# The LoRA and router columns joined to the base weights', 2184 columns in five chunks in place of four and a stage

## The chip, the cores and the metric

One core of one Trainium2 chip runs the whole kernel in a single launch. The metric is the device time of one execution in microseconds (us), the median of several runs.

## The reference, cut to what matters

A layer with 2 x 128 = 256 tokens of 2048 features: a quantised matmul with a context, attention with 32 heads, and at last a feed-forward step with a LoRA mixture of experts. The change lies in that last step:

```python
logits = x_flat @ W_router.T                      # 8 columns
probs = jax.nn.softmax(logits, axis=-1)
topk_probs, topk_idx = jax.lax.top_k(probs, 2)
topk_probs = topk_probs / jnp.sum(topk_probs, axis=-1, keepdims=True)
combine = jnp.einsum('nk,nke->ne', topk_probs, one_hot(topk_idx, 8))
h = jnp.einsum('nd,erd->ner', x_flat, A)          # 8 experts x 16 = 128 columns
hw = h * combine[:, :, None]
expert_out = jnp.einsum('ner,eor->no', hw, B) * 2.0
out = x_flat @ W_base.T + b_base + expert_out     # 2048 columns
```

`x_flat` is the layernorm of the residual x, and the result is added to x.

## The kernel before, in words

The layer runs stage by stage: context, qkv with attention, output projection (chunks OW0 to OW0 + 3), and then the part that matters here. All projections are float32 products made of two rounded parts: the high part of an operand and what is left of it (hi and lo), in three matmuls per tile of 128 rows: hi by hi, hi by lo, lo by hi.

**Chunks and pieces.** A weight matrix is worked off in chunks of 512 columns (COLS), a chunk in 4 pieces (PIECES) of 4 k tiles (KP). A piece is 128 partitions x 2048 elements. For each piece in order: SP loads it into `raw` in two DMAs (`weight_piece`, line 232) once the piece of the chunk before has been split; ScalarE copies it, rounded, to `w_hi` (`split`, line 398) once TensorE has used the piece of the chunk before; VectorE writes raw less hi to `w_lo` (`split`, line 696), which is a subtraction with two SBUF inputs; TensorE multiplies (`tokens_piece`, line 980), 12 matmuls a batch and piece, the tokens of xT stationary and the weights moving. There is one buffer per piece of `raw`, `w_hi` and `w_lo`. PSUM results go by turns to the bank pairs SET_A and SET_B.

**The order around the change** is written out by hand, one queue an engine. TensorE (from line 1177): chunk BASE0 for batch 0, with the 16 transposes of batch 1's xn after piece 2 (line 1183), then for batch 1; the stage LORA (line 1188); chunk 1 pieces 0 to 2; a wait for `hw_ready` and two transposes of h into bank 6 (line 1217); piece 3; the expert product of chunks 0 and 1 (`add_lora`, line 1205: hwT by the experts' B, 3 matmuls a batch); a wait until both updates of chunk 0 are done; chunk 2; chunk 3, batch by batch.

**The stage LORA.** The 136 columns of A and the router (AW) are split into hi and lo beside each other, 272 wide. For each k tile and batch there are 2 matmuls: hi tokens by 272 columns, lo tokens by the first 136, 64 in all, in banks 4 and 5. ScalarE copies the second half out (line 533), VectorE adds the first (line 868); this gives h and the logits.

VectorE (from line 843): the splits of BASE0 between layernorm and xT steps; the experts' B; 4 splits of LORA and 4 of chunk 1; then h, the router (lines 872 to 896, with ScalarE's exponential, line 537, and its table load), the first split of chunk 2 (line 898); a wait for the transposes, two steps that write hwT hi and lo (lines 901, 903), and then:

```python
904:            split(LORA + 2, 1)
905:            split(LORA + 2, 2)
...
914:            out_update(0, SET_B)
915:            split(LORA + 2, 3)
916:            out_update(1, SET_A)
```

`out_update` (line 907) adds the PSUM banks to x, batch by batch, and lets TensorE go on:

```python
1222:            add_lora(0, SET_B)
1223:            add_lora(1, SET_A)
1224:            pe.wait_ge(out_ready, 2)
1225:            base_chunk(2, SET_B)
```

GpSimd adds the base bias to x, chunk by chunk and batch by batch, 8 instructions of 512 columns with two SBUF inputs (line 315); it begins when the router's weights are applied to h (`hw_ready`). SP stores each chunk of x behind all its weight loads (line 272).

Of the kernel before, what the change touches and what calls it, by code (L numbers as in the profile page):

```python
# [42 lines left out]
LORA = BASE0 + 1  # L43


def perceiver_layer(nc, x_in, ctx_pieces, quant_in, qkv_pieces, qk_bias_in, v_bias_in, ow_pieces, ob_in,
# [7 lines left out]
    with ctx:  # L54
# [34 lines left out]
        h_part = soft[:, 0, :]  # L89
# [87 lines left out]
        h_part_ready = sem("h_part_ready")  # L177
# [28 lines left out]
        def _(sp):  # L206
# [54 lines left out]
            for j in range(PIECES):  # L261
                weight_piece(base_pieces, 0, BASE0, j)
            for j in range(PIECES):
                weight_piece(aw_pieces, 0, LORA, j)
            with sp.Fori(1, CH) as c:
                for j in range(PIECES):
                    weight_piece(base_pieces, c, c + LORA, j)

            for c in range(CH):
                for b in range(B):  # L270
                    sp.wait_ge(out_ready, 2 * c + b + 1)
                    sp.dma_start(out[b, :, c * COLS:(c + 1) * COLS], x[:, b, c * COLS:(c + 1) * COLS])\
                      .then_inc(stored, 16)
            sp.wait_ge(stored, 16 * CH * B)
# [44 lines left out]
        def _(act):  # L319
# [78 lines left out]
            def split(w, j, used=None, width=PIECE):  # L398

                act.wait_ge(weights_in[j], 32 * (w + 1))  # L400
                if used is not None:
                    act.wait_ge(w_used, used)
                if width == PIECE:
                    dst, src = w_hi[:, j, :], raw[:, j, :]
                else:
                    dst = w_hi[:, j, 0:2 * width].rearrange("p (k c) -> p k c", k=KP)[:, :, 0:AW]
                    src = raw[:, j, 0:width].rearrange("p (k c) -> p k c", k=KP)
                act.activation(dst, src, ACT.Copy).then_inc(w_hi_ready, 1)  # L408

            def split_next(w, j):  # L410

                split(w + 1, j, PIECES * w + j + 1)

# [101 lines left out]
            split_next(OW0 + 3, 0)  # L515
            split_next(OW0 + 3, 1)
            xT_round(8, 0)
            split_next(OW0 + 3, 2)
            split_next(OW0 + 3, 3)
# [26 lines left out]
        def _(dve):  # L546
# [149 lines left out]
            def split(w, j, width=PIECE):  # L696

                dve.wait_ge(w_hi_ready, PIECES * w + j + 1)
                if width == PIECE:
                    dst, src, hi = w_lo[:, j, :], raw[:, j, :], w_hi[:, j, :].bitcast(fp32)  # L700
                else:

                    both = w_hi[:, j, 0:2 * width].rearrange("p (k c) -> p k c", k=KP)
                    dst, hi = both[:, :, AW:2 * AW], both[:, :, 0:AW].bitcast(fp32)
                    src = raw[:, j, 0:width].rearrange("p (k c) -> p k c", k=KP)
                dve.tensor_tensor(dst, src, hi, ALU.subtract).then_inc(w_ready, 1)  # L706
# [136 lines left out]
            split(BASE0, 0)  # L843
            split(BASE0, 1)
# [5 lines left out]
            split(BASE0, 2)  # L850
# [3 lines left out]
            split(BASE0, 3)  # L854
# [5 lines left out]
            for j in range(PIECES):  # L860
                split(LORA, j, width=KP * AW)
            for j in range(PIECES):
# [35 lines left out]
            split(LORA + 2, 0)  # L898
# [5 lines left out]
            split(LORA + 2, 1)  # L904
            split(LORA + 2, 2)

            def out_update(c, bank):
                for b in range(B):
                    dve.wait_ge(bias_added, B + B * c + b + 1)
                    dve.wait_ge(out_summed, B * c + b + 1)  # L910
                    xc = x[:, b, c * COLS:(c + 1) * COLS]
                    dve.tensor_tensor(xc, xc, ps[:, bank + b, :], ALU.add).then_inc(out_ready, 1)

            out_update(0, SET_B)
            split(LORA + 2, 3)
            out_update(1, SET_A)
            for j in range(PIECES):
                split(LORA + 3, j)
            out_update(2, SET_B)
            out_update(3, SET_A)  # L920


        @block.tensor
        def _(pe):
# [55 lines left out]
            def tokens_piece(lhs_hi, lhs_lo, j, first_bank, batches, closes=True, products=ALL):  # L980

                for b in batches:
                    tok = slice(b * T, (b + 1) * T)
                    for k in range(KP):
                        kt = j * KP + k
                        cols = slice(k * COLS, (k + 1) * COLS)
                        for n in products:
                            a, w = ((lhs_hi, w_hi), (lhs_hi, w_lo), (lhs_lo, w_hi))[n]
                            ins = pe.matmul(ps[:, first_bank + b, :], a[:, kt, tok], w[:, j, cols],  # L989
# [189 lines left out]
            for j in range(PIECES):  # L1179
                piece_ready(BASE0, j)  # L1180
                tokens_piece(xT_hi, xT_lo, j, SET_B, (0,), closes=False)
# [6 lines left out]
            for j in range(PIECES):  # L1188
                piece_ready(LORA, j)
                for b in range(B):  # L1190
                    for k in range(KP):
                        kt = j * KP + k

                        for n, (a, width) in enumerate(((xT_hi, 2 * AW), (xT_lo, AW))):
                            ins = pe.matmul(ps[:, 4 + b, 0:width], a[:, kt, b * T:(b + 1) * T],  # L1195
                                            w_hi[:, j, k * 2 * AW:k * 2 * AW + width],
                                            start=kt == 0 and n == 0, stop=kt == KT - 1 and n == 1)
                ins.then_inc(w_used, 1)

            def base_chunk(c, bank, pieces=range(PIECES)):  # L1200
                for j in pieces:
                    piece_ready(LORA + c, j)
                    tokens_piece(xT_hi, xT_lo, j, bank, range(B), closes=False).then_inc(w_used, 1)

            def add_lora(c, bank, batches=range(B)):
                for b in batches:
                    tok = slice(b * T, (b + 1) * T)
                    for n, (a, w) in enumerate(((hwT_hi, expert_b_hi), (hwT_hi, expert_b_lo), (hwT_lo, expert_b_hi))):
                        ins = pe.matmul(ps[:, bank + b, :], a[:, tok], w[:, c * COLS:(c + 1) * COLS],  # L1209
                                        start=False, stop=n == 2)  # L1210
# [69 lines left out]
```

## Time and profile before

| What | Value |
|---|---|
| Time, median of 3 runs | 588.66 us (588.61 to 589.21) |
| The profiled execution's own time | 589.12 us |
| Its span | 587.3 us |
| TensorE matmul, busy | 550.8 us (94%), 2938 instructions |
| TensorE weight load, busy | 441.0 us (75%) |
| VectorE, busy | 337.1 us (57%) |
| ScalarE, busy | 269.4 us (46%) |
| GpSimd, busy | 40.1 us (7%) |

The span goes from the first to the last instruction that the profiler recorded in one execution. Weight loads overlap matmuls. A matmul's record is longer than the pitch at which matmuls follow each other, so lengths of a stream are taken from starts, or from the chain of waits. In the chain, a start is the end of what released the work, and can lie a tenth or two of a microsecond ahead of or behind the start in the engine's timeline. L12 is line 12 of the kernel; PE is TensorE, DVE VectorE, ACT ScalarE, POOL GpSimd, SP the queue of DMA issues.

### The profile page before, as it was taken

To read this page: it belongs to the slowest core of one execution; us is meant where nothing else is said; L and a number is where in the kernel's file an instruction comes from. 1 tells how busy PE (TensorE), PEld (TensorE's weight loads), DVE (VectorE), ACT (ScalarE), POOL (GpSimd) and SP (SyncE) were. 2 spreads that over 40 slices of the span, in tenths; PEclk is the share of its full clock that TensorE was granted. 3 is DMA by queue.
4 is the path that set the end of the run, shared out by engine and by line. 5 is a ranking of instruction groups with operands and counts; after the bars stand their busy time and mean duration, and the time that the engine had idled before them with its cause. 6 is when DMAs were issued, how large, how long until landed. Compare 5 with 4: busy or idle time off the path is not lost.

```text
span 587.3 us, 7743 instructions
## 1 busy us (share of the span) xinstructions
PE 550.8 (94%) x2938; PEld 441.0 (75%) x2938; DVE 337.1 (57%) x426; ACT 269.4 (46%) x331; POOL 40.1 (7%) x32
## 2 busy tenths in 40 slices
PE   0698787999999999999999999999999999999997
PEld 0243344888888888888888888888888888987885
DVE  4485667755766444664447644476095586587420
ACT  2695456434465343653435534345153263542310
POOL 5000000002500000000000000000000000019000
PEclk9999999999999999999999999999999999999999
DMA  8999998996664455544555445574259411967310
GB/s 330 421 420 422 422 419 345 321 343 207 211 216 148 151 195 177 193 144 159 189 179 187 143 166 191 176 252 144 73 184 311 149 39 42 319 251 249 110 37 36
DMA packets 55704, 127.30 MB, mean 217 GB/s; under 512 B 3712, under 2 KB 37504, under 8 KB 50816
## 3 DMA queue, kind: packets, MB, share of 16 engines
q1 hardware_dynamic: 55104, 122.78, 58.9%
q0 software_dynamic: 576, 4.19, 1.8%
q8 instruction: 16, 0.26, 0.2%
q14 instruction: 8, 0.07, 0.0%
HBM read 124.86 MB, written 2.10 MB: 216 GB/s over the span
## 4 chain that ended last, share of the span: by engine, by line
PE 84%; DMA 12%; DVE 2%; SPq 1%; ACT 1%; issue 0%; ACTq 0%; DVEq 0%
PE ps L989 44%; PE ps L1009 20%; PE ps L1019 10%; DMA ctx_raw<-ctx_pieces 8%; DMA raw<-qkv_pieces 4%; PE ps L934 2%; PE ps L1080 1%; PE ps L1103 1%; PE ps L1090 1%; PE ps L1195 1%; DVE rows L616 1%; PE ps L948 1%; PE ps L1209 1%; SPq L230 1%; SPq L211 0%
## 5 line engine op out<-in xcount | busy, mean ns | idle before, releaser
L706 DVE TENSOR_TENSOR w_lo<-raw,w_hi 128x2048 fp32r<-128x2048 f32 x80 | 190.1, 2384 | 121.4 <-ACT w_hi L408 121.2
L408 ACT ACTIVATE w_hi<-raw 128x2048 fp32r<-128x2048 f32 (+1 forms) x84 | 155.8, 1859 | 188.9 <-PE ps L989 118.4
L989 PE MATMUL ps<-w_hi,xT 128*128 128x512 f32 x512 | 158.8, 391 | 2.4 <-ACT w_hi L408 2.1
L1009 PE MATMUL ps<-xT,w_hi 128*128 128x512 f32 x512 | 124.0, 394 | 0.0
L989 PEld LDWEIGHTS ps<-w_hi,xT 128*128 128x128 f32 x512 | 95.8, 188 | 23.7 <-issue 1.8
L1009 PEld LDWEIGHTS ps<-xT,w_hi 128*128 128x128 f32 x512 | 93.9, 188 | 19.8 <-issue 0.5
L989 PE MATMUL ps<-w_lo,xT 128*128 128x512 f32 x256 | 97.7, 389 | 0.0
L1019 PEld LDWEIGHTS ps<-xT,w_lo 128*128 128x128 f32 x512 | 65.6, 191 | 2.5
L1019 PE MATMUL ps<-xT,w_lo 128*128 128x256 f32 x512 | 66.4, 283 | 0.0
L934 PE MATMUL ps<-rows,soft 128*128 128x512 f16 x128 | 50.2, 392 | 10.2 <-ACT rows L351 8.3
L989 PEld LDWEIGHTS ps<-w_lo,xT 128*128 128x128 f32 x256 | 48.1, 188 | 9.8
L989 PE MATMUL ps<-w_hi,attT_hi 128*128 128x512 f32 x128 | 50.5, 395 | 0.0
L934 PE MATMUL ps<-rows,ones_h 128*128 128x512 f16 x128 | 50.0, 391 | 0.0
L989 PE MATMUL ps<-w_hi,attT_lo 128*128 128x512 f32 x128 | 49.9, 390 | 0.0
L989 PE MATMUL ps<-w_lo,attT_hi 128*128 128x512 f32 x128 | 49.8, 389 | 0.0
L351 ACT ACTIVATE rows<-ctx_raw,quant,inv_s 128x2048 uint8<-128x2048 f32 x16 | 33.4, 2092 | 25.1 <-DMA ctx_raw<-ctx_pieces 21.1
L616 DVE TENSOR_SCALAR rows<-ctx_raw,inv_s,quant 128x2048 uint8<-128x2048 f32 x16 | 21.6, 1348 | 30.3 <-DMA ctx_raw<-ctx_pieces 23.4
L934 PEld LDWEIGHTS ps<-rows,soft 128*128 128x128 f16 x128 | 12.8, 100 | 30.6 <-issue 7.2
L733 DVE TENSOR_TENSOR group<-group,ps 128x512 f32<-128x512 f32 x16 | 11.0, 686 | 31.2 <-ACT group L422 31.2
L989 PEld LDWEIGHTS ps<-w_hi,attT_hi 128*128 128x128 f32 x128 | 24.0, 188 | 5.1 <-issue 0.2
L989 PEld LDWEIGHTS ps<-w_hi,attT_lo 128*128 128x128 f32 x128 | 24.0, 188 | 5.1
L989 PEld LDWEIGHTS ps<-w_lo,attT_hi 128*128 128x128 f32 x128 | 24.1, 188 | 4.8
(109 smaller groups left out, 373.9 us busy)
## 6 DMA issues: line engine op xcount, KB each, us to landing
raw<-qkv_pieces SPq DMA_DIRECT2D x96, 512.0 KB, 4.9
ctx_raw<-ctx_pieces SPq DMA_DIRECT2D x32, 1024.0 KB, 17.6
raw<-ow_pieces SPq DMA_DIRECT2D x32, 512.0 KB, 4.6
raw<-base_pieces SPq DMA_DIRECT2D x32, 512.0 KB, 5.3
x<-x_in SPq DMA_DIRECT2D x2, 1024.0 KB, 10.3
out<-x SPq DMA_DIRECT2D x8, 256.0 KB, 4.3
raw<-aw_pieces SPq DMA_DIRECT2D x8, 136.0 KB, 2.1
rows<-v_bias_in POOLq DMA_DIRECT2D x1, 1024.0 KB, 6.2
```

What stands on the lines that cost most here:

```text
L230: sp.dma_start(raw[:, j, part], source[c, j, :, part]).then_inc(weights_in[j], 16)
L351: act.activation(ctx_bytes[:, j, :, 0], ctx_raw[:, ctx_slot(c, j), :], ACT.Identity, scale=inv_s2[:, 0:1], bias=quant[:, 3:4]).then_inc(ct ...
L408: act.activation(dst, src, ACT.Copy).then_inc(w_hi_ready, 1)
L616: dve.tensor_scalar(ctx_bytes[:, j, :, 0], ctx_raw[:, ctx_slot(c, j), :], inv_s2[:, 0:1], quant[:, 3:4], ALU.mult, ALU.add).then_inc(ctx_o ...
L706: dve.tensor_tensor(dst, src, hi, ALU.subtract).then_inc(w_ready, 1)
L733: dve.tensor_tensor(part, part, ps[:, bank:bank + 2, COLS // 2:COLS], ALU.add).then_inc(qk_stored, 1)
L934: ins = pe.matmul(ps[:, bank, :], lhsT, moving, start=kt == 0, stop=kt == KT - 1)
L948: ins = pe.transpose(ps[:, 4 + i, t * P:(t + 1) * P], xn[:, kt * P:(kt + 1) * P], ident[:, :])
L989: ins = pe.matmul(ps[:, first_bank + b, :], a[:, kt, tok], w[:, j, cols], start=kt == 0 and n == 0, stop=closes and kt == KT - 1 and n == ...
L1009: pe.matmul(ps[:, (SET_B if pair else SET_A) + t, :], w_hi[:, i, cols], xT[:, kt, :, :].rearrange("p a n -> p (a n)"), start=kt == 0, stop ...
L1019: ins = pe.matmul(ps[:, (SET_B if pair else SET_A) + t, 0:B * T], w_lo[:, i, cols], xT_hi[:, kt, :], start=False, stop=kt == KT - 1, skip_ ...
L1080: ins = pe.matmul(ps[:, SCORES + odd, t * T:(t + 1) * T], qT[r, t, tok], kT[r, t, tok], start=True, stop=True)
```

## The change

The 136 columns of A and the router are put ahead of the base weights' 2048. The 2184 columns are worked off in five chunks: chunk 0 has the 136 and 304 base columns (440), chunks 1 to 4 have 436 base columns each. A piece is 4 x 440 = 1760 or 4 x 436 = 1744 elements. The host's layout stays as it is, so a piece is gathered from the old pieces by two DMAs: base columns 304 to 740, 740 to 1176 and 1176 to 1612 cross a border of the old chunks, and only the last chunk lies in one. The stage LORA with its 64 matmuls is gone, h is taken from chunk 0's own banks, and the splits, bias adds (10), updates (10) and stores (10) follow the new chunks.

```diff
+BASE_FIRST = 304
+BASE_NEXT = (D - BASE_FIRST) // 4
+BASE_CHUNKS = 5
+def base_columns(c):
+    return (BASE_FIRST + (c - 1) * BASE_NEXT, BASE_NEXT, 0) if c else (0, BASE_FIRST, AW)
+def base_width(c):
+    return sum(base_columns(c)[1:])
...
 # SP
+            def base_part(c, j, at, source, chunk, first, width, rows=slice(0, KP)):
+                place = raw[:, j, 0:KP * base_width(c)].rearrange("p (k n) -> p k n", k=KP)
+                taken = source[chunk, j, :, :].rearrange("p (k n) -> p k n", k=KP)
+                sp.dma_start(place[:, rows, at:at + width], taken[:, rows, first:first + width])\
+                  .then_inc(weights_in[j], 16)
+            def base_piece(c, j):
+                sp.wait_ge(w_ready, (BASE0 + c - 1) * PIECES + j + 1)
+                first, width, ahead = base_columns(c)
+                chunk, inside = first // COLS, first % COLS
+                if ahead:
+                    base_part(c, j, 0, aw_pieces, 0, 0, ahead)
+                    base_part(c, j, ahead, base_pieces, chunk, inside, width)
+                elif inside + width > COLS:
+                    here = COLS - inside
+                    base_part(c, j, 0, base_pieces, chunk, inside, here)
+                    base_part(c, j, here, base_pieces, chunk + 1, 0, width - here)
+                else:
...
 # GpSimd
-            for n in range(CH):
+            for c in range(BASE_CHUNKS):
+                first, width, _ = base_columns(c)
                 for b in range(B):
-                    xc = x[:, b, columns(n)]
-                    pool.tensor_tensor(xc, xc, rows[:, 0, columns(n)], ALU.add).then_inc(bias_added, 1)
+                    xc = x[:, b, first:first + width]
+                    pool.tensor_tensor(xc, xc, rows[:, 0, first:first + width], ALU.add).then_inc(bias_added, 1)
...
 # ScalarE
             for j in range(PIECES):
-                split(LORA, j, PIECES * BASE0 + j + 1, width=KP * AW)
-            for j in range(PIECES):
-                split_next(LORA, j)
-
-            act.wait_ge(w_used, PIECES * (LORA + 1))
-            for b in range(B):
-                act.activation(h_part[:, b * AW:(b + 1) * AW], ps[:, 4 + b, AW:2 * AW], ACT.Copy)\
-                   .then_inc(h_part_ready, 1)
+                split_base(1, j)
...
-            for w in (LORA + 1, LORA + 2):
+            for c in range(2, BASE_CHUNKS):
                 for j in range(PIECES):
-                    split_next(w, j)
+                    split_base(c, j)
...
 # VectorE
-            for j in range(PIECES):
-                split(LORA, j, width=KP * AW)
-            for j in range(PIECES):
-                split(LORA + 1, j)
+            for j in range(PIECES - 1):
+                split_base(1, j)
+            dve.wait_ge(w_used, PIECES * (BASE0 + 1))
             for b in range(B):
-                dve.wait_ge(h_part_ready, b + 1)
-                dve.tensor_tensor(h[:, b * AW:(b + 1) * AW], ps[:, 4 + b, 0:AW], h_part[:, b * AW:(b + 1) * AW],
-                                  ALU.add).then_inc(h_ready, 1)
+                dve.tensor_copy(h[:, b * AW:(b + 1) * AW], ps[:, SET_B + b, 0:AW]).then_inc(h_ready, 1)
...
-            split(LORA + 2, 0)
+            split_base(1, 3)
             dve.wait_ge(hw_turned, 1)
             dve.tensor_copy(hwT_hi, ps[:, 6, 0:B * T]).then_inc(hwT_ready, 1)
             dve.wait_ge(hwT_ready, 1)
             dve.tensor_tensor(hwT_lo, ps[:, 6, 0:B * T], hwT_hi.bitcast(fp32), ALU.subtract).then_inc(hwT_ready, 1)
-            split(LORA + 2, 1)
-            split(LORA + 2, 2)
+            for j in range(PIECES - 1):
+                split_base(2, j)
...
             out_update(0, SET_B)
-            split(LORA + 2, 3)
+            split_base(2, 3)
             out_update(1, SET_A)
             for j in range(PIECES):
-                split(LORA + 3, j)
+                split_base(3, j)
             out_update(2, SET_B)
+            for j in range(PIECES):
+                split_base(4, j)
             out_update(3, SET_A)
+            out_update(4, SET_B)
...
 # TensorE
-                tokens_piece(xT_hi, xT_lo, j, SET_B, (1,), closes=False).then_inc(w_used, 1)
-            for j in range(PIECES):
-                piece_ready(LORA, j)
-                for b in range(B):
-                    for k in range(KP):
-                        kt = j * KP + k
-                        for n, (a, width) in enumerate(((xT_hi, 2 * AW), (xT_lo, AW))):
-                            ins = pe.matmul(ps[:, 4 + b, 0:width], a[:, kt, b * T:(b + 1) * T],
...
-                ins.then_inc(w_used, 1)
+                tokens_piece(xT_hi, xT_lo, j, SET_B, (1,), width=base_width(0)).then_inc(w_used, 1)
...
             pe.wait_ge(out_ready, 4)
+            base_chunk(3, SET_A)
+            add_lora(3, SET_A)
+            pe.wait_ge(out_ready, 6)
             for b in range(B):
                 for j in range(PIECES):
-                    piece_ready(LORA + 3, j)
-                    tokens_piece(xT_hi, xT_lo, j, SET_A, (b,), closes=False)
-                add_lora(3, SET_A, (b,))
+                    piece_ready(BASE0 + 4, j)
+                    tokens_piece(xT_hi, xT_lo, j, SET_B, (b,), closes=False, width=base_width(4))
+                add_lora(4, SET_B, (b,))
```

## Rows read from the trace of the kernel before

**Rows 1.** The page's chain that ended last, shares of the span

```profile
PE 84%; DMA 12%; DVE 2%; SPq 1%; ACT 1%; issue 0%; ACTq 0%; DVEq 0%
```

**Rows 2.** The chain in order of time: start us, length us, line, number

```profile
489.13 1.75 PE ps L948 x16
...
490.88 13.62 PE ps L989 x60
...
504.50 7.52 PE ps L1195 x64
...
512.01 16.40 PE ps L989 x72
...
528.63 5.49 PE ps L989 x24
...
560.54 10.88 PE ps L989 x48
...
582.98 0.69 PE ps L1209 x3
```

**Rows 3.** TensorE's timeline at chunk 2; in brackets idle time before

```profile
537.08 0.50 PE L989 MATMUL ps<-w_hi,xT 128*128 128x512 f32 x1 [0.24 <-DVE x L912]
```

**Rows 4.** The chain in the qkv stage: 16 matmuls of 256 columns

```profile
361.50 1.91 PE ps L1019 x16
```

**Rows 5.** VectorE's timeline from the splits to the first update

```profile
497.12 0.73 DVE L706 TENSOR_TENSOR w_hi<-raw,w_hi 128x544 fp32r<-128x544 f32 x1 [1.33 <-ACT w_hi L408]
...
517.28 0.50 DVE L868 TENSOR_TENSOR soft<-ps,soft 128x136 f32<-128x136 f32 x2
...
518.69 0.16 DVE L879 RECIPROCAL route_inv<-route_sum 128x1 f32<-128x1 f32 x1 [0.27 <-ACT route_exp L537]
...
525.69 2.29 DVE L706 TENSOR_TENSOR w_lo<-raw,w_hi 128x2048 fp32r<-128x2048 f32 x1
...
528.67 0.42 DVE L901 CAST attT_lo<-ps 128x256 fp32r<-128x256 f32 x1 [0.69 <-PE ps L1217]
...
529.47 3.06 DVE L706 TENSOR_TENSOR w_lo<-raw,w_hi 128x2048 fp32r<-128x2048 f32 x1
...
532.46 3.37 DVE L706 TENSOR_TENSOR w_lo<-raw,w_hi 128x2048 fp32r<-128x2048 f32 x1
...
535.75 1.27 DVE L912 TENSOR_TENSOR x<-x,ps 128x512 f32<-128x512 f32 x2
```

**Rows 6.** GpSimd's adds: timeline, and line 302 (duration ns min/median/max)

```profile
525.96 3.17 POOL L315 TENSOR_TENSOR x<-x,rows 128x512 f32<-128x512 f32 x1 [138.50 <-DVE soft L896]
...
529.09 1.29 POOL L315 TENSOR_TENSOR x<-x,rows 128x512 f32<-128x512 f32 x1
...
L302 POOL TENSOR_TENSOR x<-x,rows x2: 4622/5643/6664, 142.5 to 147.1; 128x2048 f32<-128x2048 f32 x2
```

**Rows 7.** ScalarE's timeline: narrow and wide split, table load, exponential

```profile
504.59 0.66 ACT L408 ACTIVATE w_hi<-raw 128x544 fp32r<-128x544 f32 x1 [2.06 <-PE ps L989]
...
510.57 1.92 ACT L408 ACTIVATE w_hi<-raw 128x2048 fp32r<-128x2048 f32 x1 [0.33 <-DMA raw<-base_pieces]
...
515.40 1.28 ACT L537 ACT_TABLE_LOAD   x1
...
518.20 0.30 ACT L537 ACTIVATE route_exp<-soft,route_max 128x8 f32<-128x8 f32 x1 [1.52 <-DVE route_max L873]
```

**Rows 8.** The page's DMA issues: KB each, median us to landing

```profile
raw<-base_pieces SPq DMA_DIRECT2D x32, 512.0 KB, 5.3
```

**Rows 9.** TensorE's timeline in the context stage

```profile
22.35 0.61 PE L934 MATMUL ps<-rows,soft 128*128 128x512 f16 x1 [1.18 <-ACT soft L340]
...
27.02 0.63 PE L934 MATMUL ps<-rows,ones_h 128*128 128x512 f16 x1
...
27.44 0.46 PE L934 MATMUL ps<-rows,soft 128*128 128x512 f16 x1
...
55.94 0.38 PE L934 MATMUL ps<-rows,soft 128*128 128x512 f16 x1 [2.14 <-ACT rows L351]
```

More of the change, by code:

```diff
@@ L260, in _ @@
                     weight_piece(ow_pieces, c, c + OW0, j)
-            for j in range(PIECES):
-                weight_piece(base_pieces, 0, BASE0, j)
-            for j in range(PIECES):
-                weight_piece(aw_pieces, 0, LORA, j)
-            with sp.Fori(1, CH) as c:
+            def base_part(c, j, at, source, chunk, first, width, rows=slice(0, KP)):
[15 more added lines that the diff above has]
+                else:
+                    base_part(c, j, 0, base_pieces, chunk, inside, width, slice(0, KP // 2))
+                    base_part(c, j, 0, base_pieces, chunk, inside, width, slice(KP // 2, KP))
+            for c in range(BASE_CHUNKS):
                 for j in range(PIECES):
-                    weight_piece(base_pieces, c, c + LORA, j)
-            for c in range(CH):
+                    base_piece(c, j)
+            for c in range(BASE_CHUNKS):
+                first, width, _ = base_columns(c)
                 for b in range(B):
                     sp.wait_ge(out_ready, 2 * c + b + 1)
-                    sp.dma_start(out[b, :, c * COLS:(c + 1) * COLS], x[:, b, c * COLS:(c + 1) * COLS])\
-                      .then_inc(stored, 16)
-            sp.wait_ge(stored, 16 * CH * B)
+                    sp.dma_start(out[b, :, first:first + width], x[:, b, first:first + width]).then_inc(stored, 16)
+            sp.wait_ge(stored, 16 * BASE_CHUNKS * B)
         @block.gpsimd
@@ L311, in _ @@
             pool.wait_ge(hw_ready, B)
-            for n in range(CH):
+            for c in range(BASE_CHUNKS):
+                first, width, _ = base_columns(c)
                 for b in range(B):
-                    xc = x[:, b, columns(n)]
-                    pool.tensor_tensor(xc, xc, rows[:, 0, columns(n)], ALU.add).then_inc(bias_added, 1)
+                    xc = x[:, b, first:first + width]
+                    pool.tensor_tensor(xc, xc, rows[:, 0, first:first + width], ALU.add).then_inc(bias_added, 1)
         @block.scalar
@@ L402, in split, with split_base @@
                     act.wait_ge(w_used, used)
[L403 to L408, printed above, removed]
+                act.activation(w_hi[:, j, 0:width], raw[:, j, 0:width], ACT.Copy).then_inc(w_hi_ready, 1)
             def split_next(w, j):
                 split(w + 1, j, PIECES * w + j + 1)
+            def split_base(c, j):
+                w = BASE0 + c
+                split(w, j, PIECES * (w - 1) + j + 1, KP * base_width(c))
             def store_part(which, g, w, pair, guard=None):
@@ L514, in _ @@
             ln_root(5, 0)
-            split_next(OW0 + 3, 0)
-            split_next(OW0 + 3, 1)
+            split_base(0, 0)
+            split_base(0, 1)
             xT_round(8, 0)
-            split_next(OW0 + 3, 2)
-            split_next(OW0 + 3, 3)
+            split_base(0, 2)
+            split_base(0, 3)
             ln_root(6, 1)
@@ L698, in split, with split_base @@
                 dve.wait_ge(w_hi_ready, PIECES * w + j + 1)
[L699 to L706, printed above, removed]
+                dve.tensor_tensor(w_lo[:, j, 0:width], raw[:, j, 0:width], w_hi[:, j, 0:width].bitcast(fp32),
+                                  ALU.subtract).then_inc(w_ready, 1)
+            def split_base(c, j):
+                split(BASE0 + c, j, KP * base_width(c))
             x1_update(1, CH - 1)
@@ L842, in _ @@
             normalise(0)
-            split(BASE0, 0)
-            split(BASE0, 1)
+            split_base(0, 0)
+            split_base(0, 1)
             xT_rest(8, 0)
@@ L849, in _ @@
             ln_start(6, 1)
-            split(BASE0, 2)
+            split_base(0, 2)
             ln_finish(6, 1)
@@ L853, in _ @@
             normalise(1)
-            split(BASE0, 3)
+            split_base(0, 3)
             xT_rest(12, 1)
@@ L910, in out_update @@
                     dve.wait_ge(out_summed, B * c + b + 1)
-                    xc = x[:, b, c * COLS:(c + 1) * COLS]
-                    dve.tensor_tensor(xc, xc, ps[:, bank + b, :], ALU.add).then_inc(out_ready, 1)
+                    first, width, ahead = base_columns(c)
+                    xc = x[:, b, first:first + width]
+                    dve.tensor_tensor(xc, xc, ps[:, bank + b, ahead:ahead + width], ALU.add).then_inc(out_ready, 1)
             out_update(0, SET_B)
-            split(LORA + 2, 3)
+            split_base(2, 3)
             out_update(1, SET_A)
             for j in range(PIECES):
-                split(LORA + 3, j)
+                split_base(3, j)
             out_update(2, SET_B)
+            for j in range(PIECES):
+                split_base(4, j)
             out_update(3, SET_A)
+            out_update(4, SET_B)
         @block.tensor
@@ L1180, in _ @@
                 piece_ready(BASE0, j)
-                tokens_piece(xT_hi, xT_lo, j, SET_B, (0,), closes=False)
+                tokens_piece(xT_hi, xT_lo, j, SET_B, (0,), width=base_width(0))
                 if j == 2:
@@ L1185, in _ @@
             for j in range(PIECES):
-                tokens_piece(xT_hi, xT_lo, j, SET_B, (1,), closes=False).then_inc(w_used, 1)
-            for j in range(PIECES):
-                piece_ready(LORA, j)
-                for b in range(B):
-                    for k in range(KP):
-                        kt = j * KP + k
-                        for n, (a, width) in enumerate(((xT_hi, 2 * AW), (xT_lo, AW))):
-                            ins = pe.matmul(ps[:, 4 + b, 0:width], a[:, kt, b * T:(b + 1) * T],
-                                            w_hi[:, j, k * 2 * AW:k * 2 * AW + width],
-                                            start=kt == 0 and n == 0, stop=kt == KT - 1 and n == 1)
-                ins.then_inc(w_used, 1)
+                tokens_piece(xT_hi, xT_lo, j, SET_B, (1,), width=base_width(0)).then_inc(w_used, 1)
             def base_chunk(c, bank, pieces=range(PIECES)):
                 for j in pieces:
-                    piece_ready(LORA + c, j)
-                    tokens_piece(xT_hi, xT_lo, j, bank, range(B), closes=False).then_inc(w_used, 1)
+                    piece_ready(BASE0 + c, j)
+                    tokens_piece(xT_hi, xT_lo, j, bank, range(B), closes=False, width=base_width(c))\
+                        .then_inc(w_used, 1)
             def add_lora(c, bank, batches=range(B)):
@@ L1208, in add_lora @@
                     for n, (a, w) in enumerate(((hwT_hi, expert_b_hi), (hwT_hi, expert_b_lo), (hwT_lo, expert_b_hi))):
-                        ins = pe.matmul(ps[:, bank + b, :], a[:, tok], w[:, c * COLS:(c + 1) * COLS],
-                                        start=False, stop=n == 2)
+                        first, width, ahead = base_columns(c)
+                        ins = pe.matmul(ps[:, bank + b, ahead:ahead + width], a[:, tok], w[:, first:first + width],
+                                        start=False, stop=n == 2, skip_group_check=not c)
                     ins.then_inc(out_summed, 1)
```

10 lines of the change are left out of this document (3 added, 7 removed).

## The prediction

> **What bounds the kernel now.** I read the chain of waits first. TensorE holds 84% of it and DMA 12% [rows 1]; the DMA share is that of the context and of the qkv weights, stages that the change does not touch. So I read the chain in order of time from the first matmul of the base projection on [rows 2]. It is TensorE without a break: 60 matmuls, the 64 of the LoRA and router stage (line 1195), 72, then 24, with one interruption, in which TensorE waits for VectorE before it starts again at 537.08. TensorE's own timeline puts only 0.24 us of idleness there [rows 3]. From 480.97 (489.13 less 36 matmuls) to 583.67 TensorE is never idle for longer. So two things count: how long TensorE's stream is, and whether another engine makes it wait.
>
> **The stream.** A matmul of 512 columns follows the one before after 10.88 / 48 = 0.2267 us [rows 2], one of 256 after 1.91 / 16 = 0.1194 us [rows 4]. The line through both is 0.0121 us plus 0.419 ns a column: 0.1948 us at 436 columns, 0.1965 at 440, 0.1395 at 304. No row has those widths, but they lie between two that are measured; were the time in proportion to 512 columns it would be 0.1930 at 436, and 480 matmuls would be 0.9 us shorter, and this is the low end of this term. The high end is small too, as the line rests on two rows of the same kind of matmul.
> The columns do not change in number: 136 x 3 = 408 a tile and batch either way. Removed are 64 matmuls and 7.52 us [rows 2]. The base projection has 384 matmuls of 512 (87.05 us) and gets 96 of 440 and 384 of 436 (18.86 + 74.80 = 93.66 us). Adding the expert product takes 24 x 0.2267 = 5.44 us and will take 6 x 0.1395 + 24 x 0.1948 = 5.51 us. Sum: 93.66 + 5.51 - 87.05 - 5.44 - 7.52 = -0.84 us. The gain comes from the narrow matmuls of the old stage, which pay for 235 ns per pair of 272 and 136 columns, where the line without its fixed part would give 171.
> The Trainium skill (TensorE: Matmul & The Clock Gate, section "Back-to-back issue gap") gives N / 2.4 + 2.5 ns a matmul. By it the old stage would be only 5.6 us, the 32 more matmuls would cost 0.08 us, and this term would be no gain at all; the 7.52 us of the row decide against it.
>
> **The vector engine's order.** This is where I expect the time to go. Chunk 2 reuses the banks of chunk 0, so TensorE waits at line 1224 for out_update(0), and VectorE works its queue in order. Before, two splits (lines 904, 905) stood between the hwT steps and that update. Now there are three, those of pieces 0 to 2 of chunk 2: the split that used to come before hwT is now the last one of chunk 1. They start when hwT is done, and at that time GpSimd is busy with the bias adds.
> Prices. A split of 2048 elements takes 2.29 us, one of 544 takes 0.73 [rows 5], so 1.97 us at 1744. But while GpSimd adds, the same split took 3.06 and 3.37 us [rows 5], and GpSimd's add of 512 columns, 1.29 us alone, took 3.17 when a split was running [rows 6]: each waits until the other's instruction has ended, and they take turns. Split, add, split came out at 535.83 - 532.53 = 3.30 us a round, that is 2.29 + 1.29 less 0.28. The updates of x from PSUM show no such lengthening: 1.27 us for two [rows 5].
> The Trainium skill (SBUF — State Buffer, section "Who interferes with whom") has the rule: a VectorE instruction with two SBUF inputs and a GpSimd one that reads SBUF exclude each other for a whole instruction; the trace agrees, with 3.30 us a round.
> GpSimd's adds: 2048 columns took 4.62 us at the least, 512 take 1.29 [rows 6], so 0.84 at 304 and 1.13 at 436. A round is then 1.97 + 1.13 - 0.28 = 2.82 us.
>
> **The timetable after the change,** in this execution's times. Chunk 0, batch 0: 36 matmuls from 480.97 to 488.04, transposes 1.75 us, 60 matmuls to 501.58 (504.50 before). ScalarE reacts 0.11 us after its matmul, as 504.48 to 504.59, and splits piece (1,3) in 1.67 us (1.92 for 2048 elements, 0.66 for 544) [rows 7]; the table load of 1.28 us behind it [rows 7] ends at 504.67, after VectorE's maxima are ready (about 503.9: the split of piece (1,2) ends at 503.05, and 517.28 to 518.20 is 0.92 us [rows 5, 7]). From the exponential to VectorE's reciprocal is 0.49 us, from there to the end of the router's steps 7.00 us [rows 5, 7]: 512.16. The split of piece (1,3) runs to 514.13. TensorE needs it at 515.90, so the router is hidden with 1.8 us to spare.
> TensorE: 72 matmuls, 14.03 + 0.08 us, to 515.69; transposes to 515.90; 24 matmuls, 5.49 - 24 x 0.0319 = 4.72, to 520.62; twelve adds, 2.01 us, to 522.63.
> VectorE: hwT begins 0.25 us after the transposes are reached and takes 0.80 us, as 528.41 to 528.67 to 529.47 [rows 5]; the first of the three splits is issued at 516.74. GpSimd, held until 514.13, has ended its two adds of 304 columns at 514.84 and 515.64 and the third, of 436, at 516.73 (a held add ended 0.14 us short of the sum, 527.98 + 1.29 against 529.13, and the next began 0.04 us before that end), and issues the fourth at 516.69. If GpSimd goes first, its add ends at 517.82, the splits end at 519.65, 522.48 and 525.30. The update of chunk 0 and TensorE's restart took 1.25 us after the last split (535.83 to 537.08) and now, with 304 columns twice, 0.82: chunk 2 starts at 526.12, after 3.5 us of idleness. If VectorE goes first, everything is 0.95 us earlier, 525.17, idle 2.5 us. 0.05 us between the two issues is less than I can know.
> The rest: before 204 matmuls from 537.08 to 583.67, 46.59 us; now 306, 46.59 + 102 x 0.2267 - 306 x 0.0319 = 59.95 us. TensorE ends at 586.07 or 585.12. The last update is 76 columns narrower (0.09 us less), so the 3.66 us from there to the span's end become 3.57. Span 589.64 or 588.69 against 587.33: +2.3 or +1.35 us. On the median of the runs, 588.66 (the profiled execution itself took 589.12), that is 591.0 or 590.0. I take the middle, 590.5.
>
> **What I cost at nothing.** The weight DMAs: 40 before and after, but in rows of 304 to 1744 bytes. They landed in 5.3 us in the median with long rows [rows 8]; each new piece has over 12 us from its buffer's release to ScalarE's need, but for piece (2,3) with 6.6 us, and VectorE reaches that one only after 526. If the cover fell, a landing would have to take twice as long. The two more stores lie beside chunks 3 and 4. The copy of h from PSUM in place of ScalarE's and VectorE's pair is off the path, covered by the 1.8 us. In chunk 0 piece 2 is split at 484.8 for a use at 485.7, and xT is complete at 491.6 for a use at 492.2; those margins of 0.9 and 0.5 us are the next to fail. Of the added waits, VectorE's for the end of chunk 0 has h and the whole router queued behind it, but VectorE comes to it at 503.05, after the split of piece (1,2), and the 501.58 is past; TensorE's for the update of chunk 2 comes 40 us into the rest, some 16 us after that update.
>
> **The rivals.**
> No port collision: if the three splits ran at 1.97 us, with the 0.07 us overlap that consecutive ones show, they would end at about 522.4, the stall would be 0.7 us and the span 586.8: 588.1 us. Against it stand the 3.06 and 3.37 us.
> No stall, the other side: VectorE gets to out_update(0) before TensorE has finished its adds, which needs the third split to end by 521.8. TensorE then ends at 582.2, span 585.8: 587.2 us. It would need the collision gone and the splits begun 0.6 us sooner. For it: the splits are 15% shorter.
> The clock falls: at the start matmuls of 512 columns followed each other at 0.42 us (the 1.2 GHz level), as from 27.02 to 27.44, and this lasted 5.1 us from 22.35 on; the longest pause later, 2.14 us, left the matmul behind it at 0.38 us, the 2.4 GHz level [rows 9]. A pause of 3.5 us is longer than any here. If the clock fell, it would cost half of some 5 us: 593 us.
> The merged columns bring nothing: if narrower matmuls kept the pitch of wide ones by even 5 ns more than the line, 480 of them would add 2.4 us, about 592.9. The 256-column row speaks against it.
>
> **How the numbers follow.** The collision with three splits has 0.70, shared about evenly by its two orders; no collision 0.12; no stall 0.08; the clock 0.06; dear columns 0.04. 0.2% (1.2 us), about what a measurement of this kernel can tell from no change, puts the border at 589.84, close above which lies the earlier order, so nearly half of that order counts as no change, with most of the no-collision case. Slower 0.61, same 0.28, faster 0.11. The range 588.0 to 592.0 takes in both orders, 0.9 us for each unknown, and the no-collision case; it leaves out no stall and most of the last two.
>
> **What would show it.** Right: L1195 gone, a 436-column pitch of 0.195 us, an idle of 2.5 to 3.5 us on TensorE ahead of chunk 2 released by the update of x, three splits near 2.8 us ahead of it, adds on GpSimd in turn with them. Wrong: TensorE idle under 1 us there, splits at 1.97 us, or a pitch above 0.200.

## The result and the profile after

The changed kernel takes 594.42 us (median of 6 runs, 592.86 to 595.56), the kernel before 588.63 beside it. The ratio is 1.0098, 95% interval 1.0087 to 1.0108: slower by 1.0%. The changed kernel's runs lie 2.7 us apart, those of before 0.8.

| What | After |
|---|---|
| The profiled execution's own time | 595.56 us |
| Its span | 593.8 us |
| TensorE matmul, busy | 553.8 us (93%), 2976 instructions |
| VectorE, busy | 338.5 us (57%) |
| GpSimd, busy | 40.7 us (7%) |

The chain of waits in order of time (start us, length us, line, number), against [rows 2]; line 1007 is now the matmuls of the token products and 1217 the expert product:

```profile
488.13 1.75 PE ps L966 x16
489.87 26.23 PE ps L1007 x132
...
516.32 4.76 PE ps L1007 x24
521.08 2.05 PE ps L1217 x12
...
525.50 0.85 DVE x L927 x2
...
526.39 21.94 PE ps L1007 x96
...
549.52 18.90 PE ps L1007 x96
...
579.72 9.44 PE ps L1007 x48
589.16 0.61 PE ps L1217 x3
```

The LoRA stage is gone: no line stands for the 7.52 us of [rows 2]. TensorE ends its adds at 521.08 + 2.05 = 523.13 and goes on at 526.39; the 3.3 us between are not TensorE's. TensorE's timeline at that place, against [rows 3]:

```profile
526.39 0.73 PE L1007 MATMUL ps<-w_hi,xT 128*128 128x436 f32 x1 [3.28 <-DVE x L927]
...
527.28 0.93 PE L1007 MATMUL ps<-w_hi,xT 128*128 128x436 f32 x2
528.01 0.57 PE L1007 MATMUL ps<-w_lo,xT 128*128 128x436 f32 x1
...
532.37 0.42 PE L1007 MATMUL ps<-w_lo,xT 128*128 128x436 f32 x1
532.63 0.56 PE L1007 MATMUL ps<-w_hi,xT 128*128 128x436 f32 x2
```

Two things are to be seen. TensorE was idle for 3.28 us, released by the update of x. And the matmuls behind it follow each other at 0.363 us (527.28 to 528.01 is two of them), until 532.37; from 532.63 on at 0.197. 436 columns in 0.363 us is the 1.2 GHz level. The stretches of time (busy us and number for each engine, granted clock, DMA share, GB/s) say the same by the clock:

```profile
526.30:532.60 6.30, 6.21 (x17) 5.71 (x18) 3.12 (x4) 0.00 (x0) 5.21 (x4) 0.51 1.00 331
532.60:545.20 12.60, 12.60 (x65) 12.01 (x65) 3.95 (x2) 4.82 (x3) 0.00 (x0) 1.00 0.33 102
```

Half of some 6 us is what was lost: chunk 2 took 21.94 us and chunk 3, the same work, 18.90. VectorE's timeline ahead of the release, against [rows 5]:

```profile
512.47 1.97 DVE L720 TENSOR_TENSOR w_lo<-raw,w_hi 128x1744 fp32r<-128x1744 f32 x1
...
517.15 2.81 DVE L720 TENSOR_TENSOR w_lo<-raw,w_hi 128x1744 fp32r<-128x1744 f32 x1
...
519.88 2.89 DVE L720 TENSOR_TENSOR w_lo<-raw,w_hi 128x1744 fp32r<-128x1744 f32 x1
...
522.70 2.88 DVE L720 TENSOR_TENSOR w_lo<-raw,w_hi 128x1744 fp32r<-128x1744 f32 x1
...
525.50 0.46 DVE L927 TENSOR_TENSOR x<-x,ps 128x304 f32<-128x304 f32 x1
```

Alone, the split of piece (1,3) takes 1.97 us; the three behind the hwT steps take 2.81, 2.89 and 2.88. GpSimd's adds at the same time, against [rows 6]:

```profile
515.91 1.13 POOL L343 TENSOR_TENSOR x<-x,rows 128x436 f32<-128x436 f32 x1
...
518.08 2.87 POOL L343 TENSOR_TENSOR x<-x,rows 128x436 f32<-128x436 f32 x1
...
520.91 2.83 POOL L343 TENSOR_TENSOR x<-x,rows 128x436 f32<-128x436 f32 x1
```

One add of 436 columns is 1.13 us alone and 2.87 or 2.83 when it waits for a split: the two engines take turns, a round of 2.8 us.

### The profile page after: what moved, and what is told of

Same layout as the page of the kernel before. It is cut to its first block, busy times and chain, and to the rows that moved or that the text cites. A ratio compares the mean times of both kernels' runs of the same rounds, so it can differ in the third digit from the quotient of the medians.

```text
span 593.8 us, 7759 instructions
## 1 busy us (share of the span) xinstructions
PE 553.8 (93%) x2976; PEld 454.6 (77%) x2976; DVE 338.5 (57%) x428; ACT 269.4 (45%) x329; POOL 40.7 (7%) x34
## 4 chain that ended last, share of the span: by engine, by line
PE 83%; DMA 12%; DVE 1%; SPq 1%; ACT 1%; issue 1%; ACTq 0%; DVEq 0%
PE ps L1007 45%; PE ps L1027 20%; PE ps L1037 10%; DMA ctx_raw<-ctx_pieces 8%; DMA raw<-qkv_pieces 4%; PE ps L952 2%; PE ps L1098 1%; PE ps L1121 1%; PE ps L1108 1%; PE ps L1217 1%; DVE rows L637 1%; PE ps L966 1%; SPq L240 1%; SPq L221 0%; ACT soft L368 0%
## 5 line engine op out<-in xcount | busy, mean ns | idle before, releaser
L720 DVE TENSOR_TENSOR w_lo<-raw,w_hi 128x2048 fp32r<-128x2048 f32 (+2 forms) x84 | 194.0, 2316 | 133.6 <-ACT w_hi L431 133.4
L431 ACT ACTIVATE w_hi<-raw 128x2048 fp32r<-128x2048 f32 (+2 forms) x84 | 155.9, 1859 | 200.1 <-PE ps L1007 131.7
L1007 PE MATMUL ps<-w_hi,xT 128*128 128x512 f32 (+2 forms) x576 | 171.4, 378 | 5.4 <-DVE x L927 3.3
L1007 PEld LDWEIGHTS ps<-w_hi,xT 128*128 128x128 f32 x576 | 109.4, 191 | 20.3 <-DVE x L927 3.7
L1007 PE MATMUL ps<-w_lo,xT 128*128 128x512 f32 (+2 forms) x288 | 106.4, 376 | 0.0
L1007 PEld LDWEIGHTS ps<-w_lo,xT 128*128 128x128 f32 x288 | 54.9, 191 | 6.6
```

Source lines behind the costliest of these rows:

```text
L431: act.activation(w_hi[:, j, 0:width], raw[:, j, 0:width], ACT.Copy).then_inc(w_hi_ready, 1)
L720: dve.tensor_tensor(w_lo[:, j, 0:width], raw[:, j, 0:width], w_hi[:, j, 0:width].bitcast(fp32), ALU.subtract).then_inc(w_ready, 1)
L1007: ins = pe.matmul(ps[:, first_bank + b, 0:width], a[:, kt, tok], w[:, j, cols], start=kt == 0 and n == 0, stop=closes and kt == KT - 1 and ...
```

## The experiments

Two explanations were set against each other. Theory A: the loss is TensorE's wait for `out_update(0)`, made of three splits in turn with GpSimd's adds, and the low clock behind it. Theory B: the narrower chunks make the stream slower, by their pitch, their DMA rows or their number.

**1. The update behind one split.** The changed kernel, VectorE's order alone:

```diff
-            for j in range(PIECES - 1):
-                split_base(2, j)
+            split_base(2, 0)
...
             out_update(0, SET_B)
-            split_base(2, 3)
+            for j in range(1, PIECES):
+                split_base(2, j)
```

> Theory A (the loss is TensorE's wait for out_update(0), stretched by three splits that take turns with GpSimd's adds, and the clock that falls behind that wait): the update now stands behind one split, so it ends at about 522.6 in the changed kernel's own times, before TensorE ends its adds at 523.1. Idle time ahead of chunk 2 below 0.2 us (3.28 before), the second and third split later but ready in time, granted clock 1.000, time 588.5 to 589.5 us. Theory B (the new widths, short DMA rows or more instructions make the stream itself slower, and the wait only hides it): the wait goes but another stall takes its place, time 592 us or more.

Measured 589.07 us (588.76 to 589.48) against 588.55 of before on the same chip, ratio 1.0009 [1.0000, 1.0018]. The chain:

```profile
521.10 2.03 PE ps L1218 x12
523.14 18.90 PE ps L1008 x96
...
582.86 0.61 PE ps L1218 x3
```

No wait, and chunk 2 takes 18.90 us. Of the 5.8 us, 5.3 are undone by the place of one update. Theory B can hold for 0.5 us at most.

**2. The adds behind the splits.**

```diff
             for c in range(BASE_CHUNKS):
+                if c == 1:
+                    pool.wait_ge(w_ready, PIECES * (BASE0 + 2) + 3)
```

> GpSimd's adds from chunk 1 on wait until the three splits are done; order and widths stay. Theory A: the three splits take 1.97 us each in place of 2.81 to 2.89, the last ends at 522.9, idle time ahead of chunk 2 0.5 to 0.9 us, clock 1.000, time 589.3 to 590.3 us. If the collision is not what lengthens them, the splits stay near 2.85 us and the time near 594.4. Theory B: 592 or more.

Measured 589.98 us (589.62 to 590.69), ratio 1.0023 [1.0014, 1.0033]. VectorE's three splits, and TensorE's first matmul of chunk 2:

```profile
517.52 5.74 DVE L722 TENSOR_TENSOR w_lo<-raw,w_hi 128x1744 fp32r<-128x1744 f32 x3
...
524.07 0.46 PE L1009 MATMUL ps<-w_hi,xT 128*128 128x436 f32 x1 [0.59 <-DVE x L929]
```

Three splits in 5.74 us, 1.9 each, where they took 8.42; idle 0.59 us. The order is that of the changed kernel, so the turns with GpSimd alone carry the idle time from 0.6 to 3.3 us. This execution's mean clock, 0.995, comes mostly of a stretch in the context stage and not of chunk 2, which ran at 1.00:

```profile
57.00:61.00 4.00, 4.00 (x13) 1.47 (x11) 2.90 (x7) 2.19 (x2) 0.00 (x0) 0.57 1.01 422
524.00:543.00 19.00, 18.93 (x96) 18.06 (x97) 9.94 (x7) 4.99 (x3) 11.53 (x8) 1.00 0.73 236
```

The dip in the DMA-bound context stage comes about 1 us after TensorE has started again from a pause of 2.14 us; experiment 8 shows it closer. Means of 0.996 are listed for executions of the kernel before too, of which no trace was kept. So the mean clock of an execution is no measure of chunk 2; the stretch is.

**3. Filler matmuls in the wait.**

```diff
             add_lora(1, SET_A)
+            for n in range(14):
+                pe.matmul(ps[:, 5, :], xT_hi[:, n, 0:T], xT[:, n, :, :].rearrange("p a n -> p (a n)"),
+                          start=True, stop=True)
             pe.wait_ge(out_ready, 2)
```

> 14 matmuls of 512 columns into an unused bank fill TensorE's wait (14 x 0.2267 = 3.2 us); their results are not read. Theory A with the clock as a second part of the loss: chunk 2 still starts at 526.3 to 526.7, but its first matmuls follow each other at 0.197 us in place of 0.363, chunk 2 takes 18.9 us in place of 21.9, granted clock 1.000, time 591.5 to 592.5 us with a spread as small as that of the kernel before. If the low clock comes of something else than the idle time: 594 us or more, spread as wide as before.

Measured 592.76 us (592.42 to 592.82), ratio 1.0072 [1.0058, 1.0086]. The chain at chunk 2:

```profile
526.38 19.19 PE ps L1007 x96
```

Chunk 2 starts where it did, 526.38, and takes 19.19 us in place of 21.94. 1.7 us of the median and nearly all of the spread are gone with the idle time, though the wait itself is as long. The 0.29 us above 18.90 are a slower start behind a wait, as in experiments 2 and 8 (19.16). So the low clock is a second loss, and it comes of the idleness, not of what follows it.

**4. The kernel before with three splits.**

```diff
-            split(LORA + 2, 0)
...
-            split(LORA + 2, 1)
-            split(LORA + 2, 2)
+            for j in range(3):
+                split(LORA + 2, j)
```

> The kernel before with its four chunks of 512 and its LoRA stage, only the first split of chunk 2 moved behind the hwT steps, so that three stand ahead of out_update(0). Theory A: third split ends at about 539.1, idle time ahead of chunk 2 3.4 to 3.7 us (0.24 before), then a low clock for a part of chunk 2; time 592.3 to 595.5 us. Theory B (the new widths are to blame): 588.6 to 589.2 us.

Measured 593.51 us (593.27 to 594.50), ratio 1.0092 [1.0077, 1.0108]. VectorE's splits, TensorE's first matmul of chunk 2 and the clock of the stretches from there:

```profile
529.48 8.95 DVE L706 TENSOR_TENSOR w_lo<-raw,w_hi 128x2048 fp32r<-128x2048 f32 x3
...
539.68 0.68 PE L988 MATMUL ps<-w_hi,xT 128*128 128x512 f32 x1 [2.83 <-DVE x L911]
...
539.60:543.40 3.80, 3.72 (x9) 2.95 (x10) 3.80 (x3) 0.00 (x0) 3.80 (x2) 0.55 0.84 287
543.40:563.30 19.90, 19.90 (x89) 16.46 (x88) 7.61 (x5) 5.75 (x3) 0.69 (x1) 1.00 0.35 107
```

No column was moved, and the same loss is there: 2.83 us idle (I had said 3.4 to 3.7; the splits took 8.95 us, not 9.6), then the low level for most of 3.8 us, by which chunk 2 took 23.65 us. Theory B falls for all but the 0.5 us.

**5 to 7. What a matmul costs by its width.** In the order of experiment 1, only the columns of TensorE's matmuls in chunks 1 to 4 differ, or the distance at which tiles are read (the edit of experiment 5; the others put other pairs into `TRY`). These kernels leave columns of the layer out or take columns of a neighbouring tile, so only their pitch means something:

```diff
+TRY = {1: (440, 436), 2: (448, 436), 3: (480, 436), 4: (432, 436)}
...
-                        cols = slice(k * width, (k + 1) * width)
+                        cols = slice(k * pitch, k * pitch + width)
```

> The order of the run with the update behind one split, but TensorE's matmuls of chunks 1, 2, 3 and 4 (expert product too) are 440, 448, 480 and 432 columns wide in place of 436; so columns are taken that belong to the next tile or left out, and only the pitch from one matmul to the next is asked for. If a fixed part and a price per column are all there is (the line of the prediction): 0.1965, 0.1998, 0.2132 and 0.1931 us. If the line bends between 256 and 512 columns, as 0.1967 at 436 says: each about 0.002 us above, 0.198 to 0.199, 0.202, 0.215 and 0.195. If 440 is a dear width by itself (chunk 0 took 0.2008): chunk 1 at 0.2008, and 448 nearer the line.

> The same with 400, 384, 320 and 256 columns in chunks 1 to 4; the columns beyond are left out. By the line through 256 and 512: 0.1797, 0.1730, 0.1462 and 0.1194 us. If 256-column matmuls that read hi and lo of the features (the row the line rests on) are cheaper than those of the token products, 256 here costs 0.121 to 0.123 and all the others lie on N / 2.4 plus 0.0135 to 0.015 us: 0.181, 0.174, 0.147. Splits may begin to be late for the narrow chunks; the pitch is read inside pieces.

> The same with 436 columns in all of chunks 1 to 4, but read at distances of 436, 448, 512 and 440 columns from tile to tile (from the third on other columns than the right ones are read). If the start address of the moving rows costs something: chunk 2 and 3 (448, 512: multiples of 256 bytes) are cheaper than chunks 1 and 4, 0.1948 against 0.1967 us. If not: 0.1967 in all four within 0.0005.

One execution each: 592.04, 572.39 and 590.37 us. The chains: 448 columns (96 matmuls), 480 (96), 432 (48); then 400 (24), 384 (96), 320 (96), 256 (48); then 436 columns at distances of 448, 512 and 440:

```profile
523.33 19.42 PE ps L1009 x96
...
543.98 21.05 PE ps L1009 x96
...
566.34 9.35 PE ps L1009 x48
```

```profile
515.16 4.35 PE ps L1009 x24
...
521.44 16.76 PE ps L1009 x96
...
539.26 14.13 PE ps L1009 x96
...
560.29 5.66 PE ps L1009 x48
```

```profile
523.06 18.99 PE ps L1009 x96
...
543.25 18.99 PE ps L1009 x96
...
563.43 9.52 PE ps L1009 x48
```

| Columns | 256 | 320 | 384 | 432 | 436 | 440 | 448 | 480 | 512 |
|---|---|---|---|---|---|---|---|---|---|
| Pitch, us | 0.1179 | 0.1472 | 0.1746 | 0.1948 | 0.1967 | 0.2008 | 0.2023 | 0.2193 | 0.2267 |
| Beyond N / 2.4 GHz, ns | 11.2 | 13.9 | 14.6 | 14.8 | 15.0 | 17.5 | 15.6 | 19.3 | 13.4 |

(436 from 9.44 / 48 in experiment 1, 440 from chunk 0, where 132 matmuls in 26.23 us less 72 at 0.1969 leave 60 at 0.2008; 440 in chunk 1 of experiment 5 gave (26.40 - 12.05) / 72 = 0.1993.) So pitch is not a line in the columns: from 320 to 480 it lies above the line of the prediction. The row of 256 columns on which that line rested, 0.1194, was of another product; here 256 took 0.1179. 512 is the cheapest width beyond N / 2.4 after 256, and 480 the dearest. The distance between tiles doesn't help: 0.1978, 0.1978 and 0.1983 us against 0.1969 (chunks 2 and 3) and 0.1967 to 0.1977 (the two batches of chunk 4) at a distance of 436. That is neither of the two outcomes that I had written down. Each width that was tried here stands on one execution, and differences below some 0.001 us are within what batches of the same kernel show.

**8. The update behind two splits,** as experiment 1 with `split_base(2, 0)` and `split_base(2, 1)` ahead.

> The changed kernel with out_update(0) behind two splits in place of three. Theory A: second split ends at 522.7, updates at 523.5, idle time ahead of chunk 2 0.3 to 0.6 us, clock level kept behind it, time 589.3 to 589.9 us. Were the loss not from the number of splits ahead of the update, it stays at 592 or more.

Measured 589.85 us (589.45 to 590.40), ratio 1.0018 [1.0009, 1.0027].

```profile
523.49 0.46 PE L1008 MATMUL ps<-w_hi,xT 128*128 128x436 f32 x1 [0.47 <-DVE x L927]
523.78 0.36 PE L1008 MATMUL ps<-w_lo,xT 128*128 128x436 f32 x1
523.98 0.57 PE L1008 MATMUL ps<-w_hi,xT 128*128 128x436 f32 x2
```

Idle 0.47 us, and 0.20 us from matmul to matmul behind it: no low clock after this short pause. One, two and three splits give 589.07, 589.85 and 594.42.

The same trace shows the clock fall in the context stage. TensorE's timeline there, and the stretch that follows:

```profile
55.64 0.38 PE L953 MATMUL ps<-rows,soft 128*128 128x512 f16 x1 [2.13 <-ACT rows L379]
...
56.70:60.00 3.30, 3.30 (x9) 1.17 (x8) 2.36 (x5) 2.19 (x2) 0.00 (x0) 0.50 0.99 412
```

Behind a pause of 2.13 us the clock was low, from about 0.9 us after the restart on. It is the pause of [rows 9], which had left the clock of the kernel before high. Of the twelve traces kept, eight show it high behind a pause of 1.81 to 2.15 us at this place, and four (experiments 2, 5, 8 and 10, pauses of 2.13 or 2.14 us) show it at 0.50 for 3.4 us. In those four TensorE had also paused for 0.56 to 0.70 us some 6 us earlier; in the other eight for 0.40 us at the most. Whether that decides was not tried. So the length of the last pause alone does not tell whether the clock falls.

**9. The kernel before with its update behind one split.**

```diff
             split(LORA + 2, 1)
-            split(LORA + 2, 2)
...
             out_update(0, SET_B)
+            split(LORA + 2, 2)
             split(LORA + 2, 3)
```

> The kernel before (four chunks, LoRA stage) with out_update(0) put between the two splits that stand ahead of it. Theory A: the updates wait for TensorE's expert product, end at about 536.3 and TensorE goes on at 536.9 without idle time (0.24 before) and without the slower first matmuls of a restart (0.34 us in chunk 2): 0.3 to 0.6 us off, 588.0 to 588.3. If the order ahead of the update was no bound here: 588.5 to 588.8.

Measured 588.49 us against 588.51, ratio 0.9995 [0.9986, 1.0004]. The chain:

```profile
534.10 2.72 PE ps L1209 x12
536.82 21.76 PE ps L989 x96
...
582.38 0.69 PE ps L1209 x3
```

and chunk 2 of the kernel before:

```profile
537.08 22.10 PE ps L989 x96
```

The wait is gone, chunk 2 takes 21.76 us in place of 22.10, and TensorE ends at 583.07 in place of 583.67. Yet the medians are the same, where I had expected 0.3 us or more. The single times tell more: of the 20 executions of the kernel before, 12 took at most 588.55 us and 8 took 588.79 to 589.38; of the 11 of this kernel none took more than 588.61. The profiled execution of the kernel before, at 589.12, is of the slower sort. So the short wait ahead of chunk 2 seems to be in some executions of the kernel before and not in most; no trace of one without it was kept, so this is not shown. No kernel here has a median clearly below that of the kernel before.

**10. Long DMA rows.** As experiment 1, with the weights laid out by the host in the new chunks, both DMAs of a piece being halves of its row:

```diff
+                width = KP * base_width(c) // 2
+                source = base_pieces[c - 1, j] if c else aw_pieces[0, j]
+                for h in range(2):
+                    part = slice(h * width, (h + 1) * width)
+                    sp.dma_start(raw[:, j, part], source[:, part]).then_inc(weights_in[j], 16)
```

> The changed kernel with the update behind one split, and the weights laid out by the host in the new chunks, so that each DMA has rows of 3488 or 3520 bytes in place of 304 to 1744. Theory: rows cost nothing, as every piece is in long before ScalarE needs it: landing falls, time 588.8 to 589.3 us like the run with short rows (589.07). If short rows do cost (the end of the span, where the stores follow, or the pitch of the matmuls beside them): 588.5 or less.

Measured 588.99 us (588.75 to 589.47), against 589.07 with short rows. The page's DMA issues (KB each, median us to landing) of the changed kernel (experiment 1 has the same 4.6), then of this one:

```profile
raw<-base_pieces SPq DMA_DIRECT2D x8, 436.0 KB, 4.6
```

```profile
raw<-base_pieces SPq DMA_DIRECT2D x32, 436.0 KB, 3.9
```

Landing falls from 4.6 to 3.9 us and nothing follows from it.

## Why the prediction was wrong

**The sign and the place were right.** TensorE waits ahead of chunk 2 for `out_update(0)`, behind three splits in turn with GpSimd's adds (experiments 1, 2 and 4). I had two orders, idle 2.5 or 3.5 us, too close to call; it was the one with GpSimd ahead: the split issued at 517.15 took 2.81 us, as it waited for an add that ended at about 518.1. Chunk 2 started at 526.39, against 526.12, after 3.28 us. The round of 2.82 us was measured as 2.8. The router was hidden, as said, its last product ready before TensorE asked.

**The step that failed is the clock.** I made it a rival with a chance of 0.06, on the grounds that a pause of 2.14 us had left it high [rows 9], and put nothing of it into the sum, though the sum itself came to a pause of 3.5 us, longer than any in the trace. It fell for chunk 2 behind the 3.28 us here and the 2.83 us of experiment 4, and not behind 0.47 or 0.59. Nor were the grounds sound: the very pause of 2.14 us has the low level behind it in four of twelve traces (experiment 8). Its price is the difference to experiment 3: 1.7 us in the median, 2.75 us in the profiled execution (21.94 less 19.19). It carries the spread of 2.7 us: the fastest execution, 592.86 us at a mean clock of 0.999, is next to experiment 3's 592.76, and the two slowest, 595.49 and 595.56, have means of 0.994. My 2.5 us for it was of the right size. Without it the time would be 592.8, still above my 591.0 for that order and above the range's 592.0, so three smaller terms had to miss as well.

**The second miss is the stream: -0.84 us forecast, a gain that is not there.** The removed stage and the pitch of 512 columns were right, but 436 columns cost 0.1967 us, not 0.1948, and 440 cost 0.2008, not 0.1965: 384 x 0.0019 + 96 x 0.0043 = 1.1 us. With that, 32 more matmuls eat all that the narrow matmuls of the LoRA stage had wasted. The new columns with no stall (experiment 1) end their last add at 583.47, the old ones with no stall (experiment 9) at 583.07: the stream is 0.4 us longer, not 0.84 shorter. The rival of dear columns had this mechanism at 5 ns a matmul and a chance of 0.04; it was 1.9 and 4.3 ns. By the Trainium skill's N / 2.4 + 2.5 ns (TensorE: Matmul & The Clock Gate, section "Back-to-back issue gap") the merging would bring nothing either; the runs agree with that outcome, though by other parts: the fixed part was 11 to 19 ns here, and the old stage 7.52 us [rows 2].

**A third, small one is the end.** From TensorE's end to the span's end it took 593.77 - 589.76 = 4.0 us, not 3.57; in experiment 1 587.33 - 583.47 = 3.9. With a last chunk of 512 columns this stretch was 3.66 us in all three traces that have it (before, experiments 4 and 9), in the traces with a narrower one 3.8 to 4.3, and long weight rows don't shorten it (experiment 10, 4.1). What makes it longer wasn't tried.

**A fourth is the base.** The sum gave 2.31 us beyond the span of the profiled execution, which had taken 589.12 us, and I put them on the median of 588.66. If most executions lack the short wait that the profiled one has (experiment 9), a sum made against the one with the wait comes out some 0.5 us too low against the median: 589.12 + 2.31 is 591.4.

For the profiled execution the miss can be laid out in full. The span was 593.77 - 589.64 = 4.13 us longer than the sum: 2.75 for the clock, 0.27 up to the start of chunk 2 and 0.67 behind it for the stream, 0.44 for the end.

That experiment 1 stays 0.5 us behind the kernel before is the stream and the end too: in the profiled executions of experiments 1 and 9, neither with a wait, the spans are 587.33 and 586.73, of which 0.40 us lie in the stream and 0.20 in the end; their medians are 589.07 and 588.49. In medians the whole loss is then this 0.5 us, 3.7 us for the wait and its restart (592.76 - 589.07) and 1.7 us for the clock (594.42 - 592.76). These are differences of neighbouring runs, so that they add up is no test of them.

**What I cost at nothing held:** the short DMA rows (experiment 10), the margins in chunk 0, the two new waits, the stores. The no-collision rival was tried in experiment 2: I had said 0.7 us idle, it was 0.59; its time was 590.0 and not 588.1, by the stream, the end and the base.

## What to carry to other kernels

When tiles become narrower, count again what stands in each in-order queue ahead of the instruction that frees a buffer: an engine whose total load falls can still be late, since the time in which it may be late shrinks too. Where the sum gives a pause of TensorE longer than any that the trace shows harmless, the clock's fall belongs in the sum and not among the unlikely rivals. And one trace in which a pause did no harm does not clear that length: the same pause of some 2.1 us had the low clock behind it in four traces here and not in the others. Take the pitch of a matmul from a row at its own width, or leave a few nanoseconds for it: 480 instructions turn 2 ns into a microsecond.

## What the runs showed of the hardware that was not expected

The pitch of these matmuls beyond N / 2.4 GHz isn't constant and doesn't rise evenly: 11.2 ns at 256 columns, 15.0 at 436, 19.3 at 480 and 13.4 at 512, so that 480 columns cost only 7.4 ns less than 512. At the low clock level 436 columns took 0.363 us, which is N / 1.2 GHz with nothing beyond. The clock was low behind a pause of 2.83 us in experiment 4 and of 3.28 us in the changed kernel, and behind one of 2.13 or 2.14 us in four traces, where the same pause left it high in others. The fall came at different places: in the changed kernel within the pause (the granted clock was 1.00 up to 525.6 and 0.50 from 526.0, before the restart at 526.39), in experiment 8 about 0.9 us after the restart. The first matmuls behind a short wait cost some 0.26 us more with 436 columns (experiments 2 and 8, 19.16 against 18.90) and 0.34 with 512 (22.10 against 21.76), at an unchanged clock.
